# Evicting and clearing two neighbouring PSUM banks with one ScalarE instruction in an adjacency build

## The chip, the cores and the metric

One core of a Trainium2 chip runs the whole program. The metric is device time in microseconds of one execution; the median of three runs of the kernel before is 5025.81 us (5016.26 to 5029.3).

## What is computed

Four graph layers run over 6250 nodes with 64 features and 200000 edges (`src`, `dst`). Each layer sums, for every node, rows of other nodes along its edges:

```
agg = segment_sum(x[src], dst)              # layers 0 to 2, with weights by degree in 0 and 2
x   = layernorm(x + layer(x, agg))
h   = relu(concat(x[src], x[dst]) @ W1 + b1) # layer 3, per edge
x   = layernorm(x + mean over src of (h @ W2 + b2) * sigmoid(gate))
```

The kernel turns the sums of layers 0 to 2 into matrix products with a dense adjacency matrix, which it first builds: entry (source, destination) is the number of edges between the two. Destinations are drawn as 6250 u^2, so low destinations have many edges and high ones few.

## The kernel before, in words

**Order.** The program sorts the edges (up to some 500 us), makes tables of where each piece of the sorted list falls, builds the adjacency matrix and writes it to HBM (551 to 1317 us), runs layers 0 to 2 by reading it back three times, and ends with the per-edge layer from about 2130 us on.

**Strips, windows, items.** The adjacency matrix has 50 strips of 128 source nodes (49 with edges, one of padding), and each strip 14 windows of 448 destinations (`WPT`, `WIN`). The sorted list is cut into chunks of 128 edges. An item is one chunk met with one window: 2262 items, padded to 2272. A strip with edges has 46 items on average; its first window 9.5, its second 4.6, and the last ones 2.1 to 2.3.

**VectorE** (L683, L689) makes for 16 items at a time the one-hot sources (one operation) and for each item the one-hot destinations (128x448), and adds to `hot_ready` after each four. It reuses the place of four items when TensorE is through with the four that stood there 16 items ago (`item_done`).

**TensorE** (L1481 to L1491) runs a loop of 32 items. At its head it loads packed words into registers. Before each group of four items it waits on `evicted` until the bank of the last of the four has been cleared (L1486), and before each eight on `hot_ready`. Each item is a weight load and a matmul of 448 columns that adds into a PSUM bank, one bank for each window, seven banks in turn (`RINGW`).

**ScalarE** (L1246 to L1258) walks through the windows. For each it waits on `item_done` until the window's last item is in, evicts the bank to one of two strip buffers in SBUF (L1254), and then clears the bank of the window before it (L1238 by way of L1258), which adds 1 to `evicted`. The strip's last window is cleared right behind. At a strip's head it loads the windows' ends into registers (L1248) and waits until the strip buffer's last store is out.

**SyncE** stores a strip when its last clear has counted (L1123, L1124). A short VectorE loop behind the build handles entries that are too large for one bf16; it and everything later wait for the build.

Of the kernel before, what the change touches and what calls it, by code (L numbers as in the profile page):

```python
# [8 lines left out]
ACT = mybir.ActivationFunctionType  # L9
# [41 lines left out]
WIN = 448  # L51
WPT = MCOLS // WIN
assert WIN * WPT == MCOLS
WINDOWS = NTP * WPT
RINGW = 7
# [6 lines left out]
HOTS = 16  # L62
# [60 lines left out]
def build_gnn(nc, x_in, src_in, dst_in, w0, b0, u1, v1, w2l, b2l, w1, b1, w2, b2, wg, bg, out):  # L123
# [11 lines left out]
    with ExitStack() as ctx:  # L135
        def sb(name, shape, dt):
            return ctx.enter_context(nc.sbuf_tensor(name, shape, dt))

        def sem(name):
            return ctx.enter_context(nc.semaphore(name))  # L140
# [73 lines left out]
        stage = sb("stage", [P, 2, MCOLS], BF16)  # L214
# [30 lines left out]
        zero_col = sb("zero_col", [P, 1], F32)  # L245
# [48 lines left out]
        ps = ctx.enter_context(nc.psum_tensor("ps", [P, 8, 512], F32))  # L294
# [64 lines left out]
        item_done = sem("item_done")  # L359
        evicted = sem("evicted")  # L360
        strip_out = sem("strip_out")
# [60 lines left out]
        def repeat(col, n):  # L422

            return col.to_broadcast([col.shape[0], n])
# [760 lines left out]
        def _(e):  # L1185
# [19 lines left out]
            for k, n in enumerate(turns):  # L1205
# [6 lines left out]
                for bank in range(4):  # L1212
                    e.wait_ge(turned, 4 * k + bank + 1)
                    r = slice(bank * 512, bank * 512 + 512)
# [22 lines left out]
            def clear(bank):  # L1237
                e.activation(ps[:, bank, 0:WIN], repeat(zero_col[:], WIN), ACT.Copy).then_inc(evicted, 1)  # L1238
# [4 lines left out]
            e.wait_ge(dve, mark["need"])  # L1243
            e.wait_ge(dve, mark["ctl"])
            ends = [e.alloc_register(f"strip_ends{k}") for k in range(WPT // 2)]
            with e.Fori(0, NTP // 2) as r:  # L1246
                for h in range(2):
                    e.load(ends, need_tab[0:1, bass.ds(r * WPT + h * (WPT // 2), WPT // 2)])  # L1248
                    e.wait_ge(stored[h], r * 16 + 16)
                    for v in range(WPT):  # L1250
                        if v % 2 == 0:
                            both = e.snap(ends[v // 2])
                        e.wait_ge(item_done, ((both >> 12 if v % 2 else both) & 4095) + 2 * HOTS)
                        e.activation(stage[:, h, v * WIN:(v + 1) * WIN], ps[:, v % RINGW, 0:WIN], ACT.Copy  # L1254
                                     ).then_inc(strip_out, 1)
                        for u in ([v - 1] if v else []) + ([v] if v == WPT - 1 else []):
                            e.wait_ge(strip_out, r * (2 * WPT) + (h * WPT + u + 1))
                            clear(u % RINGW)  # L1258


            def turn_items(b):
# [10 lines left out]
            for layer in range(3):  # L1272
# [11 lines left out]
                for g in range(EG):  # L1284
                    n, w = layer * EG + g, (min(8 * g + 8, NTP) - 8 * g) * D
# [406 lines left out]
```

## Time and profile before

| what | value |
|---|---|
| median of three runs | 5025.81 us |
| profiled execution, its own time | 5028.49 us |
| its span (first to last instruction) | 5026.8 us |
| the build, first VectorE operation to last clear | 551.4 to 1317.1 us |
| ScalarE evictions L1254 | 700, 557 ns on average |
| ScalarE clears L1238 | 707, 569 ns on average |
| TensorE matmuls L1490 | 2272, 400 ns on average, overlapping |
| VectorE one-hots L689 | 2272, 330 ns on average, overlapping |
| ScalarE clear of seven banks L1268 | 3, 3160 ns on average |

Times in rows are microseconds from the start of the span. PE is TensorE's matmuls, PEld its weight loads, DVE VectorE, ACT ScalarE. An instruction's recorded length overlaps the next one's on its engine, so the distance between starts, not the length, is what an engine spends. "x4" on a row is four instructions in line, the length from the first's start to the last's end; in brackets stands the idle time before them and what the profile puts it down to. PEclk is the granted TensorE clock as a share of full speed.

### The profile page before, as it was taken

The page shows a single profiled execution, that of the slowest core. Times are in us where ns is not written, and L with a number is a line of the kernel's source. Part 1 is how long each engine was busy: PE and PEld are TensorE (multiplying, and loading weights), DVE is VectorE, ACT ScalarE, POOL GpSimd, SP SyncE. Part 2 cuts the span into 40 slices and gives each one's busy share as a digit, 9 for nine tenths or more (in the row PEclk, how much of TensorE's full clock was granted, in tenths as well). Part 3 has the DMA queues.
Part 4 walks back from the last instruction along what each step waited for, and adds up shares of the span by engine and source line. Part 5 has one row for each costly group of instructions (what it writes and reads, how often), then busy time and mean ns, then how long its engine had stood idle before and what let it go on. Part 6 is the DMA issues. An engine that isn't in the chain of part 4 may idle for free.

```text
span 5026.8 us, 126694 instructions
## 1 busy us (share of the span) xinstructions
PE 4044.9 (80%) x39351; PEld 3145.4 (63%) x39352; DVE 2221.5 (44%) x6639; ACT 1759.7 (35%) x3887; POOL 1607.6 (32%) x1778
## 2 busy tenths in 40 slices
PE   7772688888798999957797887998877988888786
PEld 3441344444598989845676665777666766666665
DVE  9998899999604030232222222222222222222224
ACT  7771588888400000122222222222222222222222
POOL 0000100000001010165555555555555555555553
PEclk9885799999899999967767677666767676676766
DMA  1000122222597979611111111111111111111111
GB/s 39 3 2 9 61 102 112 105 102 102 208 344 261 345 267 350 235 39 37 40 39 38 38 39 38 40 40 38 40 37 40 39 39 36 39 40 37 39 39 31
DMA packets 182749, 443.37 MB, mean 88 GB/s; under 512 B 52923, under 2 KB 111555, under 8 KB 176159
## 3 DMA queue, kind: packets, MB, share of 16 engines
q1 hardware_dynamic: 131503, 387.98, 22.3%
q0 software_dynamic: 51040, 53.55, 5.3%
q10 hardware_dynamic: 144, 1.05, 0.1%
q8 instruction: 34, 0.56, 0.0%
q14 instruction: 28, 0.23, 0.0%
HBM read 356.29 MB, written 86.12 MB: 88 GB/s over the span
## 4 chain that ended last, share of the span: by engine, by line
PE 49%; DVE 15%; another core or an unknown queue 10%; issue 10%; ACTq 6%; ACT 4%; DMA 4%; DVEq 1%; POOL 0%; SPq 0%; PEldq 0%; POOLq 0%
PE ps L1519 10%; PE ps L1627 9%; PE ps L1649 8%; DVE x L535 8%; PE ps L1637 7%; PE ps L1624 7%; PE ps L1490 6%; DVE rows L689 4%; DMA rows<-adjacency 4%; ACTq L1325 2%; ACTq L1319 2%; ACTq L1324 2%; ACT stage L1254 1%; PE ps L1409 1%
## 5 line engine op out<-in xcount | busy, mean ns | idle before, releaser
L1048 POOL DMA_INDIRECT x<-b_table,gidx x1568 | 1491.0, 951 | 1291.8 <-ACT x L1327 791.7
L895 DVE TENSOR_TENSOR x<-x,ps 128x256 f32<-128x256 f32 x440 | 185.3, 421 | 1597.0 <-ACT x L1340 1359.2
L1334 ACT ACTIVATE x<-ps,b1col 64x512 f32<-64x512 f32 x440 | 298.7, 679 | 1517.6 <-remote 851.6
L1637 PE MATMUL ps<-w2cat,x 65*128 65x128 f32 x3520 | 687.9, 352 | 103.2 <-ACT x L1334 71.6
L1627 PEld LDWEIGHTS ps<-ident,x 128*64 128x64 f32 x3520 | 604.5, 187 | 231.5 <-issue 196.1
L1649 PE MATMUL ps<-x 128*128 128x65 f32 x3520 | 631.0, 339 | 136.8 <-DVE x L895 100.5
L1627 PE MATMUL ps<-ident,x 128*64 128x128 f32 x3520 | 682.2, 352 | 70.1 <-issue 69.1
L1490 PE MATMUL ps<-rows 128*128 128x448 bf16 x2272 | 617.7, 400 | 147.8 <-DVE rows L689 72.5
L1519 PE MATMUL ps<-x,rows 128*128 x22050 | 689.6, 194 | 50.6 <-DVEq L776 33.1
L1637 PEld LDWEIGHTS ps<-w2cat,x 65*128 65x128 f32 x3520 | 581.8, 249 | 223.7 <-issue 145.0
L1519 PEld LDWEIGHTS ps<-x,rows 128*128 128x128 bf16 x22050 | 671.6, 99 | 68.9 <-issue 59.8
L1649 PEld LDWEIGHTS ps<-x 128*128 128x128 f32 x3520 | 606.0, 259 | 159.9 <-DVE x L895 126.5
L1624 PE MATMUL ps<-x 128*64 128x512 bf16 x1320 | 527.4, 525 | 199.2 <-issue 149.6
L1490 PEld LDWEIGHTS ps<-rows 128*128 128x128 bf16 x2272 | 329.1, 145 | 436.3 <-issue 309.9
L689 DVE TENSOR_SCALAR rows<-iota_c,x 128x448 bf16<-128x448 bf16 x2272 | 579.4, 330 | 25.9 <-PE ps L1490 24.0
L1254 ACT ACTIVATE stage<-ps 128x448 bf16<-128x448 f32 x700 | 387.4, 557 | 119.1 <-PE ps L1490 108.4
L535 DVE TENSOR_TENSOR x<-x 128x512 f32<-128x512 f32 (+2 forms) x570 | 406.0, 770 | 17.7 <-ACT x L1215 12.1
L887 DVE TENSOR_SCALAR x<-iota_f,stage 128x128 f32<-128x128 f32 x1760 | 397.6, 305 | 0.2 <-issue 0.2
L1238 ACT ACTIVATE ps<-zero_col 128x448 f32<-128x448 f32 x707 | 395.4, 569 | 0.0
L1624 PEld LDWEIGHTS ps<-x 128*64 128x64 bf16 x1320 | 136.4, 133 | 335.6 <-issue 254.3
L1327 ACT ACTIVATE x<-x 128x256 f32 x442 | 184.0, 416 | 443.8 <-issue 376.4
L904 DVE TENSOR_TENSOR stage<-stage,ps 128x65 f32 x440 | 98.2, 223 | 434.8 <-issue 173.3
(269 smaller groups left out, 2289.1 us busy)
## 6 DMA issues: line engine op xcount, KB each, us to landing
rows<-adjacency SPq DMA_DIRECT2D x150, 800.0 KB, 6.1
rows<-adjacency SPq DMA_DIRECT2D x150, 768.0 KB, 6.0
adjacency<-stage SPq DMA_DIRECT2D x50, 1568.0 KB, 5.2
x<-src_rows SPq DMA_DIRECT2D x440, 128.0 KB
x<-b_table,gidx POOLq DMA_INDIRECT x1568
key_rows<-x ACTq DMA_DIRECT2D x1, 1024.0 KB, 4.4
b_table<-AGG SPq DMA_DIRECT2D x1, 1024.0 KB, 6.6
out_dram<-X SPq DMA_DIRECT2D x1, 1024.0 KB
```

The costliest lines, as they stand in the source:

```text
L535: ins = e.tensor_tensor(view(b, high, down), view(a, 0, down), view(a, 1, down), op)
L689: ins = e.tensor_scalar(hot_dst[:, k, :], iota_c[:], rel_col[:, bass.ds(i0 + k, 1)], None, ALU.is_equal)
L887: ins = e.tensor_scalar(OS[:, s, j, :], iota_f[:], src_items[:, bass.ds(G * i + j, 1)], None, ALU.is_equal)
L1048: e.indirect_dma_start(out=BGT[:, s, j, :], out_offset=None, in_=b_table, in_offset=bass.IndirectOffsetOnAxis(ap=gidx[:, s * G + j:s * G + ...
L1238: e.activation(ps[:, bank, 0:WIN], repeat(zero_col[:], WIN), ACT.Copy).then_inc(evicted, 1)
L1254: e.activation(stage[:, h, v * WIN:(v + 1) * WIN], ps[:, v % RINGW, 0:WIN], ACT.Copy).then_inc(strip_out, 1)
L1490: e.matmul(psf[:, bass.ds(at_bank, WIN)], hot_src[:, k // HOTS, :, k % HOTS], hot_dst[:, k % HOTS, :], start=False, stop=False, skip_group ...
L1519: ins = e.matmul(acc_ps[:, t, :], rows[:, h, c:c + P], x3[:, bass.ds(2 * pr + h // 2, 1), k * D:(k + 1) * D] .rearrange("p a f -> p (a f)" ...
L1624: e.matmul(ps[0:D, u, :], AT[:, s, k * D:(k + 1) * D], OT[:, u, :], start=(k == 0), stop=False, skip_group_check=True)
L1627: ins = e.matmul(ps[0:D, u, j * P:(j + 1) * P], BT[:, s, j * D:(j + 1) * D], ident[:], start=False, stop=(j == G - 1), skip_group_check=True)
L1637: ins = e.matmul(ps[:, 2 + u, j * P:(j + 1) * P], H[0:D + 1, u, j * P:(j + 1) * P], w2cat[:], start=True, stop=True)
L1649: ins = e.matmul(ps[:, 4 + u, 0:D + 1], OS[:, s, j, :], MG[:, u, j, :], start=(j == 0), stop=(j == G - 1))
```

## The change

The windows of a strip are taken in runs of two neighbouring banks: (0,1), (2,3), (4,5), then 6 alone because bank 6 is the ring's last, then (7,8), (9,10), (11,12), and 13 alone. ScalarE waits for the last item of a run's last window, evicts the run with one instruction (896 columns from two banks to two neighbouring places of the strip buffer), and then clears the run before it with one instruction that adds 2 to `evicted`. TensorE's waits, VectorE's and the stores are as before.

```diff
--- before.py
+++ after.py
@@ -1243,19 +1243,25 @@
             e.wait_ge(dve, mark["need"])
             e.wait_ge(dve, mark["ctl"])
             ends = [e.alloc_register(f"strip_ends{k}") for k in range(WPT // 2)]
+            runs_of = [(v, min(2, RINGW - v % RINGW)) for v in range(WPT) if v % RINGW % 2 == 0]
+
+            def clear_run(v, size):
+                e.activation(ps[:, v % RINGW:v % RINGW + size, 0:WIN], repeat(zero_col[:], size * WIN)
+                             .rearrange("p (a n) -> p a n", a=size), ACT.Copy).then_inc(evicted, size)
+
             with e.Fori(0, NTP // 2) as r:
                 for h in range(2):
                     e.load(ends, need_tab[0:1, bass.ds(r * WPT + h * (WPT // 2), WPT // 2)])
                     e.wait_ge(stored[h], r * 16 + 16)
-                    for v in range(WPT):
-                        if v % 2 == 0:
-                            both = e.snap(ends[v // 2])
-                        e.wait_ge(item_done, ((both >> 12 if v % 2 else both) & 4095) + 2 * HOTS)
-                        e.activation(stage[:, h, v * WIN:(v + 1) * WIN], ps[:, v % RINGW, 0:WIN], ACT.Copy
-                                     ).then_inc(strip_out, 1)
-                        for u in ([v - 1] if v else []) + ([v] if v == WPT - 1 else []):
-                            e.wait_ge(strip_out, r * (2 * WPT) + (h * WPT + u + 1))
-                            clear(u % RINGW)
+                    for n, (v, size) in enumerate(runs_of):
+                        last_v = v + size - 1
+                        both = e.snap(ends[last_v // 2])
+                        e.wait_ge(item_done, ((both >> 12 if last_v % 2 else both) & 4095) + 2 * HOTS)
+                        e.activation(stage[:, h, v * WIN:(v + size) * WIN].rearrange("p (a n) -> p a n", a=size),
+                                     ps[:, v % RINGW:v % RINGW + size, 0:WIN], ACT.Copy).then_inc(strip_out, size)
+                        for u, run in ([runs_of[n - 1]] if n else []) + ([(v, size)] if n == len(runs_of) - 1 else []):
+                            e.wait_ge(strip_out, r * (2 * WPT) + (h * WPT + u + run))
+                            clear_run(u, run)
 
 
             def turn_items(b):
```

## Rows read from the trace of the kernel before

**Rows 1.** Windows: stretch, us; busy PE, PEld, DVE, ACT, POOL; PEclk; DMA share, GB/s.

```profile
551.00:1309.00 758.00, 611.77 (x2256) 326.59 (x2256) 731.59 (x2415) 638.93 (x1390) 0.00 (x0) 0.97 0.25 104
1276.00:1281.00 5.00, 4.42 (x14) 2.20 (x15) 3.09 (x9) 2.81 (x6) 0.00 (x0) 0.66 0.38 161
1281.00:1286.00 5.00, 4.51 (x20) 2.56 (x18) 4.99 (x17) 4.98 (x12) 0.00 (x0) 1.00 0.00 0
```

**Rows 2.** Waits between 551 and 1317 us: total us, times, longest us.

```profile
PE ps L1490 <- ACT ps L1238: 47.6, 41, 2.9
DVE rows L689 <- PE ps L1490: 24.0, 33, 3.5
```

**Rows 3.** Timeline of weight loads, strip 12: start us, length us, engine, line, [idle before].

```profile
744.37 0.80 PEld L1490 LDWEIGHTS ps<-rows 128*128 128x128 bf16 x4 [0.28 <-issue]
746.75 0.80 PEld L1490 LDWEIGHTS ps<-rows 128*128 128x128 bf16 x4 [1.58 <-issue]
747.83 0.81 PEld L1490 LDWEIGHTS ps<-rows 128*128 128x128 bf16 x4 [0.28 <-issue]
749.03 0.82 PEld L1490 LDWEIGHTS ps<-rows 128*128 128x128 bf16 x4 [0.38 <-issue]
750.13 0.83 PEld L1490 LDWEIGHTS ps<-rows 128*128 128x128 bf16 x4 [0.28 <-issue]
751.34 0.82 PEld L1490 LDWEIGHTS ps<-rows 128*128 128x128 bf16 x4 [0.38 <-issue]
752.45 0.82 PEld L1490 LDWEIGHTS ps<-rows 128*128 128x128 bf16 x4 [0.28 <-issue]
```

**Rows 4.** Timeline of VectorE, strip 12: the first operation of 16 items.

```profile
742.01 1.23 DVE L683 TENSOR_TENSOR rows<-aggT,x 128x2048 bf16<-128x2048 bf16 x1
...
747.10 1.22 DVE L683 TENSOR_TENSOR rows<-aggT,x 128x2048 bf16<-128x2048 bf16 x1
```

**Rows 5.** Timeline of ScalarE, strips 11 and 12.

```profile
739.53 1.08 ACT L1238 ACTIVATE ps<-zero_col 128x448 f32<-128x448 f32 x2
...
744.83 0.54 ACT L1254 ACTIVATE stage<-ps 128x448 bf16<-128x448 f32 x1
...
747.42 0.54 ACT L1254 ACTIVATE stage<-ps 128x448 bf16<-128x448 f32 x1 [0.72 <-PE ps L1490]
...
749.22 0.54 ACT L1254 ACTIVATE stage<-ps 128x448 bf16<-128x448 f32 x1
749.64 0.56 ACT L1238 ACTIVATE ps<-zero_col 128x448 f32<-128x448 f32 x1
750.11 0.55 ACT L1254 ACTIVATE stage<-ps 128x448 bf16<-128x448 f32 x1
```

**Rows 6.** Groups by line and form: ScalarE's clear of seven banks.

```profile
L1268 ACT ACTIVATE ps<-zero_col 128x3584 f32<-128x3584 f32 x3 | 9.5, 3160 | 1.0 <-DVE X L833 1.0
```

**Rows 7.** Timeline of ScalarE and weight loads in the last strip.

```profile
1308.67 0.58 ACT L1238 ACTIVATE ps<-zero_col 128x448 f32<-128x448 f32 x1
...
1309.58 0.57 PEld L1490 LDWEIGHTS ps<-rows 128*128 128x128 bf16 x3 [2.74 <-issue]
```

**Rows 8.** Timeline of weight loads, strips 21 and 39.

```profile
885.96 0.79 PEld L1490 LDWEIGHTS ps<-rows 128*128 128x128 bf16 x4 [0.41 <-issue]
...
888.24 0.80 PEld L1490 LDWEIGHTS ps<-rows 128*128 128x128 bf16 x4 [0.38 <-issue]
...
1156.90 0.82 PEld L1490 LDWEIGHTS ps<-rows 128*128 128x128 bf16 x4 [0.29 <-issue]
...
1161.58 0.83 PEld L1490 LDWEIGHTS ps<-rows 128*128 128x128 bf16 x4 [0.39 <-issue]
1162.69 0.79 PEld L1490 LDWEIGHTS ps<-rows 128*128 128x128 bf16 x4 [0.28 <-issue]
```

**Rows 9.** Timeline of ScalarE, strip 39.

```profile
1155.54 0.54 ACT L1254 ACTIVATE stage<-ps 128x448 bf16<-128x448 f32 x1
```

**Rows 10.** Timeline of weight loads, strip 47.

```profile
1276.57 0.80 PEld L1490 LDWEIGHTS ps<-rows 128*128 128x128 bf16 x4 [2.77 <-issue]
```


## The prediction

> **What bounds the kernel now.** I read the page's slices first: only the adjacency build (551 to 1317 us of the span) holds the changed lines, and everything behind it begins when its last clear is done. So I looked for the engine that sets the pace there. In the windows view [rows 1] VectorE is busy 731.59 of 758 us, TensorE 611.77, ScalarE 638.93: none is idle for long, and ScalarE is not the fullest. The table of waits [rows 2] names ScalarE's clears as what ended 47.6 us of TensorE's idle time, and TensorE as what ended 24.0 us of VectorE's. Read alone, the first says that ScalarE holds TensorE up. The order of instructions says otherwise.
>
> Take strip 12 (items 551 to 596 of the list; the windows hold 10, 4, 4, 4, 2, 3, 3, 2, 3, 2, 3, 2, 2, 2 items). TensorE's weight loads come in fours [rows 3]: groups begin 1.08 to 1.21 us apart, and where the loop of 32 items turns (744.37 to 746.75) 2.38 us apart. Eight groups are therefore about 4 x 1.10 + 3 x 1.20 + 2.38 = 10.38 us. VectorE needs 5.09 us for 16 items [rows 4], 10.18 us for the same 32. TensorE's own order of loads, register work and the turn of its loop is the slower of the two by 0.2 us in 10.4, and VectorE waits the difference out. At the turn the bank asked for had long been cleared: the group at 746.75 needs window 6 of the strip, and its bank, the second of two clears in 1.08 us from 739.53, was free at 740.61 [rows 5]. So most of the 47.6 us are TensorE's loop turns with ScalarE's name on them, and ScalarE is off the path. What it must not do is clear a bank late: TensorE has no speed to spare with which to win such a delay back.
>
> **What the change removes.** Of 28 ScalarE instructions a strip 12 go: six pairs of evictions and six pairs of clears. One eviction of 448 columns takes 0.54 us [rows 5], a clear of 3584 columns 3.16 us [rows 6], so a column costs 2.62 us / 3136 = 0.835 ns and 448 more columns 0.374 us. Neighbours start 0.42 (eviction to clear) and 0.47 us (clear to eviction) apart [rows 5]; without the columns' 0.374 that leaves 0.05 and 0.10 us that a merge saves, 0.15 us for each pair of pairs, 0.9 us a strip, about 45 us of ScalarE time over 50 strips. It lies beside TensorE's 15 us a strip and is worth nothing as long as ScalarE is not the bound.
>
> **What it adds: lateness.** Before, window v is cleared after window v+1 has been evicted. Afterwards a pair (v, v+1) is cleared after the pair behind it has been evicted, thus after window v+3 is done, and by instructions that run longer. With seven banks TensorE had five windows of room (v+2 to v+6); for the first window of a pair it now has three, two or less since a group of four items waits for the bank of its last item. The pieces: pair eviction to pair clear 0.42 + 0.37 = 0.80 us, pair clear to next eviction 0.47 + 0.37 = 0.84, a pair clear lasts 0.57 + 0.37 = 0.94, and from the end of a clear to the matmul that waited 0.33 us at 1309.25 [rows 7]; I take 0.25, since the load's own record starts later than the wait ends. Windows 3 and 5 of strip 12 end with the first item of the group loaded at 744.37 and the second of that at 746.75, and their evictions begin at 744.83 and 747.42 [rows 3, 5]: an item at place p of a group loaded at s can be evicted from s + 0.45 + 0.22p on.
>
> Strip 12, by [rows 3, 5]:
> - Eviction of (2,3) when window 3 can go, 744.83; clear of (0,1) from 745.63.
> - Eviction of (4,5) when window 5 can go, 747.42; clear of (2,3) from 748.22 to 749.16, seen at 749.41. The group at 749.04 ends in window 9 and needs window 2's bank: 0.37 us late.
> - ScalarE is free at 749.06; eviction of 6, clear of (4,5) from 749.48 to 750.42, seen at 750.67. The group at 750.14, now 750.51, needs window 4's bank: 0.16 more, together 0.53.
> - Eviction of (7,8) at 750.32 (ScalarE busy until then), clear of 6 from 751.12 to 751.69, seen at 751.94. The group at 751.35, now 751.88: 0.06 more.
> - Window 10 can go at 750.13 + 0.45 + 0.44 + 0.53 = 751.55, ScalarE is free at 751.59; eviction of (9,10), clear of (7,8) from 752.39 to 753.33, seen at 753.58. The group at 752.46, now 753.05, opens strip 13 and needs window 7's bank: 0.53 more, in sum 1.12 us.
>
> Windows 0 to 6 of the next strip hold 29 items, so nothing is late there and the sum starts anew, shifted. How much a strip loses depends on where the loop turn falls, for the turn hides a late clear. Low end: strip 21, whose turn comes ahead of window 8. Window 10 can go at 885.96 + 0.45 + 0.22 = 886.63, clear of (7,8) from 887.43 to 888.37, seen 888.62 against 888.25 [rows 8]: 0.37 us. High end: strip 39. Window 3 is evicted at 1155.54 [rows 9], clear of (0,1) ends 1157.28, seen 1157.53 against 1156.91: 0.62; then window 10 can go at 1161.58 + 0.45 + 0.62 = 1162.65, clear of (7,8) ends 1164.39, seen 1164.64 against 1162.70 + 0.62 = 1163.32: 1.32 more, 1.94 in all [rows 8]. Going through eleven strips so (12, 13, 20, 21, 29, 30, 36, 39 to 42) gives 0.4 to 1.9, on average 1.0, near strip 12. I take 1.0.
>
> **The sum.** 49 strips with edges x 1.0 = +49 us; bounds 18 and 95. The last strip, of one item a window, is bound by ScalarE: merging saves 0.9 us there and the rougher ring costs about as much; 0, between -2 and +2. The store of a strip waits for its last clear and lands within the next strip; nothing is queued behind it that the build needs. The wait on window 1 in place of window 0 at a strip's head falls in ScalarE's idle time. If a pair instruction cost two whole singles (1.09 us in place of 0.92), each late clear would be 0.3 us later, +65 us in all; if it cost no more than one single, strip 12 would lose nothing and strip 39 about 0.5, some 0.2 us a strip, +10. The profiled execution took 5028.49 us (span 5026.8 and 1.7 around it): 5077. The median of the runs is 2.7 us lower, so **5075 us**.
>
> The Trainium skill, Perfetto Trace Analysis, section Optimizing Scalar/DVE Operations, says both things: grouping into larger operations helps an engine that is saturated, and where it isn't but causes bubbles elsewhere, breaking instructions up lets work be done sooner. By its first half this is the faster rival below (5002 us), by its second half the change goes the wrong way; ScalarE's 638.93 of 758 us in the trace put it under the second.
>
> **Rivals.**
> *Faster, ScalarE was the bound.* If the 47.6 us were real waits for clears, fewer and larger instructions would shorten them, decided at the last windows of each strip, where two items of TensorE's take less time than ScalarE's 0.89 us a window. For it: the table of waits. Against it: the loop turns. VectorE, the next engine, can give back no more than its 24.0 us of idle [rows 2]: 5002 us. Chance 0.08.
> *No change: the late clears are swallowed.* After a wait TensorE would run groups at four matmuls of 0.22 us, 0.88, instead of 1.1 to 1.2, and win 0.5 us back in two groups. For it: 20 matmuls in 4.51 us busy right after the stall of 1276 to 1281 [rows 1]. Against it: there the loads had queued up while TensorE ran slow; a wait at the head of a group stops the queue itself. Time 5026 to 5041. Chance 0.17.
> *Much slower: the clock falls too.* In 1276 to 1281, behind a turn at which the loads stood still for 2.77 us [rows 10], the granted clock was 0.66, between the levels of 1.2 and 2.4 GHz, and a matmul took 4.42/14 = 0.32 us instead of 4.51/20 = 0.23 [rows 1]. A late clear beside a loop turn makes the usual idle of 1.58 us [rows 3] longer. Ten matmuls of 0.09 us more in some 40 strips are +36 us: 5111. Against it: most late clears add 0.4 to 0.6 us to a gap of 0.3. Chance 0.13. The Trainium skill, TensorE: Matmul & The Clock Gate, section on psum-queue depth-cycling, reports just that: short idles between groups that cycle through banks made the clock swing; the build's 0.97 before shows little of it.
>
> **Chances.** Forecast 0.62 (own range 5055 to 5095), the three rivals 0.08, 0.17 and 0.13. What a measurement of this kernel can tell from no change is about 0.3%, 15 us. Faster 0.08, same 0.17, slower 0.75. The range for eight in ten leaves out the faster case, most of the unchanged one and the far end of the clock's: 5030 to 5115.
>
> **What would show it.** 400 evictions and 407 clears, pairs at 0.92 and 0.94 us, ScalarE's busy time in the build down by some 110 us; the build about 49 us longer; groups that need windows 9, 11 and the next strip's 0 starting 0.25 us after a pair clear ends, a pattern absent now; granted clock still near 0.97; stages behind the build unchanged in length. The prediction is wrong if TensorE's groups keep their 10.4 us for 32 items, or if the build gets longer with no group waiting on a clear.

## The result and the profile after

The changed kernel takes 5091.34 us (median of 10 runs, 5076.98 to 5102.6); the kernel before, beside it, 5017.14 us (10 runs, 4989.57 to 5037.54). The ratio is 1.0144 with a 95% interval of 1.0122 to 1.0167: slower by 74 us where 49 was forecast, inside the range.

The profiled execution takes 5098.67 us, 70.2 more than that of before. The windows view shows where (same columns as [rows 1]). First the changed kernel's build and what follows it:

```profile
550.00:1377.00 827.00, 626.12 (x2273) 329.33 (x2273) 750.47 (x2417) 603.69 (x807) 0.00 (x0) 0.95 0.23 95
1377.00:5096.90 3719.90, 3072.75 (x34446) 2612.08 (x34446) 995.87 (x3452) 809.83 (x1880) 1579.32 (x1727) 0.75 0.32 96
```

Then the same two stretches of the kernel before:

```profile
551.00:1317.10 766.10, 618.11 (x2273) 329.16 (x2273) 732.90 (x2417) 646.93 (x1408) 0.00 (x0) 0.96 0.25 103
1317.10:5026.80 3709.70, 3093.62 (x34446) 2630.05 (x34446) 995.10 (x3452) 804.76 (x1879) 1571.33 (x1727) 0.75 0.32 96
```

From the first VectorE operation to the end of the last clear the build went from 765.7 to 826.7 us, +61.0. ScalarE is busy for 43 us less in it and TensorE does the same 2272 matmuls. The other 10 us lie behind the build, in code that is the same in both kernels; executions of the kernel before differ among themselves by 48 us, so I put no cause to them.

ScalarE's groups by form in the changed kernel, and the waits of the build (total us, times, longest us), which answer to [rows 2]:

```profile
L1249 ACT ACTIVATE ps<-zero_col 128x896 f32<-128x896 f32 x300 | 276.8, 923 | 0.0
L1260 ACT ACTIVATE stage<-ps 128x896 bf16<-128x896 f32 x300 | 275.2, 918 | 221.4 <-PE ps L1496 218.6 <-issue 0.7
L1249 ACT ACTIVATE ps<-zero_col 128x448 f32<-128x448 f32 x100 | 55.5, 555 | 0.0
L1260 ACT ACTIVATE stage<-ps 128x448 bf16<-128x448 f32 x100 | 54.3, 543 | 1.9 <-PE ps L1496 1.8
```

```profile
ACT stage L1260 <- PE ps L1496: 220.4, 152, 6.1
PE ps L1496 <- DVE rows L689: 92.1, 87, 4.6
PE ps L1496 <- ACT ps L1249: 79.4, 109, 3.8
DVE rows L689 <- PE ps L1496: 57.8, 110, 4.4
```

The change does what it says: 300 pairs and 100 singles of each kind, pairs at 0.92 us. ScalarE now waits 220 us for TensorE, and TensorE waits for ScalarE 109 times instead of 41. That table can lay a loop turn on ScalarE's name, so I matched each group of four items with the clear it needs. A group counts as waiting when its first matmul starts within 0.45 us of that clear's end. In the 49 strips with edges 3 groups waited before and 134 wait now. By the window of their last item, 36 of them open the next strip with its window 0, 24 are at window 7, 26 at 9, 16 at 11, 21 at 13, 11 at others. A group's gap is the time from the last matmul's start of the group ahead to its own first one's; what a gap has more than the same group's in the kernel before is extra. With the last strip's, 137 waiting groups away from a loop turn hold 55.7 us of extra gap; all other groups together hold 0.1, and the gaps at the 70 loop turns are 131.3 us in sum against 131.6. The last 5 us lie inside groups, where more matmuls started over 0.3 us apart (133 against 104), as they do at the lower clock.

Strip 12 once more, weight loads (answering to [rows 3]) and ScalarE (answering to [rows 5]) in the changed kernel:

```profile
757.90 0.79 PEld L1496 LDWEIGHTS ps<-rows 128*128 128x128 bf16 x4 [0.32 <-issue]
760.53 0.79 PEld L1496 LDWEIGHTS ps<-rows 128*128 128x128 bf16 x4 [1.84 <-issue]
761.66 0.79 PEld L1496 LDWEIGHTS ps<-rows 128*128 128x128 bf16 x4 [0.33 <-issue]
763.32 0.79 PEld L1496 LDWEIGHTS ps<-rows 128*128 128x128 bf16 x4 [0.88 <-issue]
764.52 0.79 PEld L1496 LDWEIGHTS ps<-rows 128*128 128x128 bf16 x4 [0.41 <-issue]
765.86 0.80 PEld L1496 LDWEIGHTS ps<-rows 128*128 128x128 bf16 x4 [0.55 <-issue]
767.43 0.80 PEld L1496 LDWEIGHTS ps<-rows 128*128 128x128 bf16 x4 [0.77 <-issue]
768.61 0.36 PEld L1496 LDWEIGHTS ps<-rows 128*128 128x128 bf16 x2 [0.38 <-issue]
```

```profile
758.41 0.92 ACT L1260 ACTIVATE stage<-ps 128x896 bf16<-128x896 f32 x1 [1.39 <-PE ps L1496]
759.23 0.91 ACT L1249 ACTIVATE ps<-zero_col 128x896 f32<-128x896 f32 x1
761.27 0.92 ACT L1260 ACTIVATE stage<-ps 128x896 bf16<-128x896 f32 x1 [1.13 <-PE ps L1496]
762.08 0.91 ACT L1249 ACTIVATE ps<-zero_col 128x896 f32<-128x896 f32 x1
762.92 0.53 ACT L1260 ACTIVATE stage<-ps 128x448 bf16<-128x448 f32 x1
763.35 0.92 ACT L1249 ACTIVATE ps<-zero_col 128x896 f32<-128x896 f32 x1
764.18 0.92 ACT L1260 ACTIVATE stage<-ps 128x896 bf16<-128x896 f32 x1
764.98 0.56 ACT L1249 ACTIVATE ps<-zero_col 128x448 f32<-128x448 f32 x1
765.47 0.92 ACT L1260 ACTIVATE stage<-ps 128x896 bf16<-128x896 f32 x1
766.29 0.91 ACT L1249 ACTIVATE ps<-zero_col 128x896 f32<-128x896 f32 x1
```

The pair (4,5) is evicted at 761.27; only then, at 762.08, the pair (2,3) is cleared, until 762.99, and the group that ends in window 9 loads at 763.32, after 0.88 us of standing still where [rows 3] has 0.38. The clear that ends at 764.27 lets the group at 764.52 go, that of 765.54 the one at 765.86, and the one of (7,8), 767.20, the group at 767.43.

### The profile page after: what moved, and what is told of

It reads as the page before. It is cut to its first block, busy times and chain, and to the rows that moved or that the text cites. A ratio compares the mean times of both kernels' runs of the same rounds, so it can differ in the third digit from the quotient of the medians.

```text
span 5096.9 us, 125494 instructions
## 1 busy us (share of the span) xinstructions
PE 4029.8 (79%) x39351; PEld 3124.7 (61%) x39352; DVE 2239.7 (44%) x6639; ACT 1721.1 (34%) x3287; POOL 1615.7 (32%) x1778
## 4 chain that ended last, share of the span: by engine, by line
PE 46%; DVE 15%; issue 12%; another core or an unknown queue 11%; ACTq 6%; DMA 4%; ACT 4%; DVEq 1%; POOL 1%; SPq 0%; POOLq 0%; PEldq 0%
PE ps L1525 10%; PE ps L1633 8%; DVE x L535 8%; PE ps L1643 7%; PE ps L1655 7%; PE ps L1630 7%; PE ps L1496 5%; DVE rows L689 4%; DMA rows<-adjacency 4%; ACTq L1325 2%; ACTq L1331 2%; ACTq L1330 1%; ACT ps L1249 1%; ACT x L1346 1%
## 5 line engine op out<-in xcount | busy, mean ns | idle before, releaser
L1048 POOL DMA_INDIRECT x<-b_table,gidx x1568 | 1498.3, 956 | 1290.4 <-ACT x L1333 810.8
L689 DVE TENSOR_SCALAR rows<-iota_c,x 128x448 bf16<-128x448 bf16 x2272 | 592.9, 332 | 67.4 <-PE ps L1496 57.8
L1260 ACT ACTIVATE stage<-ps 128x896 bf16<-128x896 f32 (+1 forms) x400 | 329.5, 824 | 223.3 <-PE ps L1496 220.4
L1249 ACT ACTIVATE ps<-zero_col 128x896 f32<-128x896 f32 (+1 forms) x400 | 327.6, 831 | 0.0
```

Source lines behind the costliest of these rows:

```text
L689: ins = e.tensor_scalar(hot_dst[:, k, :], iota_c[:], rel_col[:, bass.ds(i0 + k, 1)], None, ALU.is_equal)
L1048: e.indirect_dma_start(out=BGT[:, s, j, :], out_offset=None, in_=b_table, in_offset=bass.IndirectOffsetOnAxis(ap=gidx[:, s * G + j:s * G + ...
L1249: e.activation(ps[:, v % RINGW:v % RINGW + size, 0:WIN], repeat(zero_col[:], size * WIN) .rearrange("p (a n) -> p a n", a=size), ACT.Copy) ...
L1260: e.activation(stage[:, h, v * WIN:(v + size) * WIN].rearrange("p (a n) -> p a n", a=size), ps[:, v % RINGW:v % RINGW + size, 0:WIN], ACT. ...
```

## The experiments

Theory A is the prediction's: the first bank of a pair is cleared late. Rival B: the two-bank instructions cost TensorE something by themselves. The eight kernels ran on two other chips, on which the kernel before takes 5094 and 5095 us; so times are given as ratios to it there, and the build's length, first VectorE operation to end of last clear, is the finer measure (765.7 us before, 826.7 after the change). It is read from one profiled execution of each kernel, and from the kernel before only on the first chip; three of the eight came to 765.9 to 767.3 us on the other two.

**The same instructions, cleared at once.** Each run is cleared right behind its own eviction.

```diff
-for u, run in ([runs_of[n - 1]] if n else []) + ([(v, size)] if n == len(runs_of) - 1 else []):
+for u, run in [(v, size)]:
```

> The changed kernel, but a run is cleared right behind its own eviction and not behind the next run's. The same 16 instructions a strip, of the same sizes. Theory A (late clears: the first bank of a pair is cleared only when the pair behind it is done and evicted): a pair's banks are now free 0.92 + 0.94 us and some 0.1 of waiting after window v+1 is done, instead of after window v+3 is done; worked through strip 12 no group is late. The build goes from 826.7 us back to 766 to 776, the time to within 0.2% of the kernel before, and the pairs keep their 0.92 us. Rival B (the two-bank instructions themselves hold TensorE up, by their length or by reading two banks beside the one being written): the instructions are unchanged, so the build stays within 10 us of 827.

Measured: build 784.7 us, ratio 1.005 (1.0027 to 1.0074), pairs at 0.90 and 0.92 us. With all its two-bank instructions kept, the build gets 42 of 61 us back, so these are not B's; the late pairs below settle the rest. But 784.7 is above the 766 to 776 expected, and 53 groups still wait, 30 of them at a strip's opening. ScalarE's rows in strip 12 of this kernel show why:

```profile
752.44 0.92 ACT L1260 ACTIVATE stage<-ps 128x896 bf16<-128x896 f32 x1
753.44 0.92 ACT L1249 ACTIVATE ps<-zero_col 128x896 f32<-128x896 f32 x1
754.30 0.90 ACT L1260 ACTIVATE stage<-ps 128x896 bf16<-128x896 f32 x1
755.29 0.92 ACT L1249 ACTIVATE ps<-zero_col 128x896 f32<-128x896 f32 x1
756.14 0.90 ACT L1260 ACTIVATE stage<-ps 128x896 bf16<-128x896 f32 x1
```

From an eviction to its own clear 0.99 us pass instead of 0.80, because the clear must wait until the eviction has ended. A pair takes 1.85 us instead of 1.64, ScalarE falls behind along the strip (its last eviction starts 2.6 us after the window is done, median, in the kernel before 1.6), and window 7's bank, whose pair is also evicted and cleared by the longer instructions, is late for the next strip's opening.

**The same order, single instructions.** Both banks of a run are evicted, then both of the run before cleared, each by its own instruction.

```diff
+for w in range(v, v + size):
+    ...
+    e.activation(stage[:, h, w * WIN:(w + 1) * WIN], ps[:, w % RINGW, 0:WIN], ACT.Copy).then_inc(strip_out, 1)
+for u, run in ...:
+    for w in range(u, u + run):
+        e.wait_ge(strip_out, r * (2 * WPT) + (h * WPT + w + 1))
+        clear(w % RINGW)
```

> The changed kernel's order with the old instructions: each bank is evicted and cleared by an instruction of its own (28 a strip), but both banks of a run are cleared only after both windows of the next run are evicted. Theory A: lateness without longer instructions. In strip 12 the groups that need window 13 and the next strip's 0 come late by 0.47 and 0.21 us, 0.68 instead of 1.12; the build is 20 to 40 us longer than before (786 to 806). Rival B (the two-bank instructions cost it): no such instruction is left, so the build is within 5 us of 766.

Measured: build 791.1 us, ratio 1.0041 (1.0012 to 1.007), 96 waiting groups, 38 of them at a strip's opening, 18 each at windows 9 and 13. Order alone, with no two-bank instruction, costs 25 us.

**Order and the longer evictions.** Evictions in pairs, clears one by one.

```diff
-clear_run(u, run)
+for w in range(u, u + run):
+    clear(w % RINGW)
```

> Half of the change: evictions in pairs, in the changed kernel's order, but each bank cleared by an instruction of its own (22 a strip). Theory A: the clear of a pair's first bank ends 0.37 us earlier than with pair clears, while ScalarE needs more time per pair; strip 12 comes to about 0.95 us late instead of 1.12, so the build lies between the singles in pair order (791) and the whole change (827): 800 to 822. Rival B (a cost of its own in each two-bank instruction): half of 61 us, 796, with no more groups waiting on clears than in the singles.

Measured: build 810.8 us, ratio 1.0113 (1.0046 to 1.0181), 134 waiting groups. With the one before and the whole change this makes a ladder: order +25, longer evictions +20, longer clears +16, together 61. Each step delays the clear, and each adds waiting or lengthens it.

**Two pairs where the banks are not needed soon, two where they are.** The lists of runs:

```diff
+runs_of = [(0, 1), (1, 1), (2, 1), (3, 1), (4, 1), (5, 1), (6, 1), (7, 1), (8, 1), (9, 2), (11, 2), (13, 1)]  # late pairs
+runs_of = [(0, 1), (1, 1), (2, 1), (3, 1), (4, 1), (5, 1), (6, 1), (7, 2), (9, 2), (11, 1), (12, 1), (13, 1)]  # mid pairs
```

> Only the pairs (9,10) and (11,12) are merged, the other windows are evicted and cleared singly (24 instructions a strip). Theory A: the banks of windows 9 to 12 are next needed by windows 2 to 5 of the next strip, behind its long windows 0 and 1, so no group waits; build 766 within 4 us, time the same within 0.3%. Rival B: two of six pairs, a third of 61 us, so +20.

> Only the pairs (7,8) and (9,10) are merged (24 instructions a strip, as many as with the late pairs). Theory A: window 7's bank is cleared only when window 10 is done and evicted, and the next strip's window 0 waits for it: 0.55 us in strip 12, 0.37 in strip 21, 1.3 in strip 39; build 20 to 40 us longer (786 to 806), and all waiting groups are those that open a strip. Rival B: a third of 61 us, +20 and spread over the groups that need other windows too.

Measured: late pairs 766.5 us, 3 waiting groups, ratio 1.002 (0.9995 to 1.0045); mid pairs 794.0 us, 53 waiting groups, 36 of them at a strip's opening, ratio 1.0049 (1.0033 to 1.0066). The two kernels have the same 24 instructions a strip and the same two-bank forms. So instructions of two banks cost nothing that shows by themselves, and B is out. What sets the price is how soon the bank is asked for: window 7's is cleared when window 10 is done and evicted, and then only windows 11 to 13, of some two items each, lie ahead of the next strip's window 0, which needs it; the banks of 9 to 12 are needed behind the next strip's 14 items of windows 0 and 1. Not all waits lay where I had put them: 17 groups at window 13 wait too, for window 6's bank, which is now cleared behind the eviction of (7,8).

**ScalarE relieved in the kernel before.** Clears of half a bank; the other half keeps its old sums, so the adjacency is wrong and only the time counts.

```diff
-e.activation(ps[:, bank, 0:WIN], repeat(zero_col[:], WIN), ACT.Copy).then_inc(evicted, 1)
+e.activation(ps[:, bank, 0:WIN // 2], repeat(zero_col[:], WIN // 2), ACT.Copy).then_inc(evicted, 1)
```

> The kernel before with clears of 224 columns instead of 448, so half of each bank keeps its old sums and the adjacency is wrong. ScalarE saves 0.187 us a window, 131 us over the build. Theory A (ScalarE is off the path before): build 766 within 4 us, the waits that the table lays on ScalarE's clears stay near 40 to 50 us, since they are turns of TensorE's loop. Rival C (ScalarE's clears do bound the build): the waits go and the build loses up to 24 us, 742.

Measured: build 765.9 us, ratio 1.0005 (0.9964 to 1.0045). ScalarE's clears and evictions in the build fell from 792 to 647 us in summed lengths and its waits for TensorE rose to 234.7, and nothing was won. The waits that the table lays on ScalarE stayed, though no group of the 49 strips started within 0.45 us of its clear:

```profile
ACT stage L1254 <- PE ps L1490: 234.7, 226, 5.4
PE ps L1490 <- ACT ps L1238: 45.1, 37, 3.4
```

So most of the 47.6 us of [rows 2] were not waits for clears: in the kernel before 39.3 of them lie at loop turns, 1.6 at heads of other groups, and 6.6 in the last strip, where TensorE does wait. The forecast's first rival has nothing to win in the strips with edges.

**Fewer loop turns.** TensorE's loop body has 64 items, 35 turns and a tail of 32; once with single banks, once with the change.

```diff
-with e.Fori(0, NI // HOTS // 2) as r:
-    e.load(packed, pack_tab[0:1, bass.ds(r * (2 * HOTS // PACK), 2 * HOTS // PACK)])
-    for k in range(2 * HOTS):
+TURN = 2
+def add_items(r, count):
+    e.load(packed[0:count // PACK], pack_tab[0:1, bass.ds(r * (2 * HOTS // PACK), count // PACK)])
+    for k in range(count):
         ...
+whole = NI // HOTS // 2 // TURN
+with e.Fori(0, whole) as rr:
+    add_items(rr * TURN, TURN * 2 * HOTS)
+if NI // HOTS // 2 % TURN:
+    add_items(whole * TURN, NI // HOTS // 2 % TURN * 2 * HOTS)
```

> The kernel before with TensorE's loop turning every 64 items instead of 32 (35 turns and a tail of 32 items written out). Theory A (TensorE's own issue, with a turn of 1.68 us in place of a gap of 0.45, sets the pace): 35 turns less are worth 43 us to TensorE, and VectorE's 5.07 us for 16 items, 720 us in all, becomes the floor; build 735 to 748, VectorE's waits on TensorE nearly gone. Rival D (VectorE or ScalarE is the bound already): build 762 to 766.

Measured: build 767.3 us, ratio 1.0007 (0.9977 to 1.0038). This misses theory A's 735 to 748 and lies beside rival D's 762 to 766: half the turns brought nothing. Weight loads of this kernel between two turns:

```profile
712.87 0.79 PEld L1493 LDWEIGHTS ps<-rows 128*128 128x128 bf16 x4 [0.88 <-issue]
...
717.94 0.82 PEld L1493 LDWEIGHTS ps<-rows 128*128 128x128 bf16 x4 [0.89 <-issue]
...
724.24 0.87 PEld L1493 LDWEIGHTS ps<-rows 128*128 128x128 bf16 x4 [2.08 <-issue]
```

Between turns TensorE now catches VectorE up and takes its pace, 5.07 us for 16 items (712.87 to 717.94). But the turn grew: the loads stand still for 2.08 us instead of 1.58 [rows 3], and over all 35 turns the gap is 91.4 us, 2.61 each, against 131.6 for 70, 1.88 each. 64 items take 21.2 us (median) in place of two times 10.40. What in the turn lengthens (loading 16 registers, the jump, or fetching the longer body) was not tried and stays open.

> The changed kernel with TensorE's loop turning every 64 items. Theory A: the late clears stay, and fewer turns hide fewer of them; but TensorE now has about 0.3 us in 10 over VectorE and can win some back. Build 785 to 810, that is 40 to 60 us over the loop of 64 with single banks. Rival E (the loss came from late clears meeting loop turns and pulling the clock down): less than 25 us over the loop of 64 with single banks.

Measured: build 817.7 us, 50.4 over the loop of 64 with single banks, ratio 1.0115 (1.0039 to 1.0191), 149 waiting groups. The difference is as theory A has it, the absolute length is not, since the base did not move. Of the 50.4 us, 38 lie between groups and 12 inside them. The builds of the two loops of 64, with single banks and with the change:

```profile
549.60:1317.00 767.40, 618.38 (x2273) 329.61 (x2273) 729.27 (x2417) 644.99 (x1408) 0.00 (x0) 0.96 0.25 103
549.70:1367.40 817.70, 632.15 (x2273) 330.81 (x2273) 738.33 (x2417) 602.72 (x807) 0.00 (x0) 0.92 0.23 96
```

Rival E's upper end was 25 us, and the 38 between groups alone are above it, so the clock is not the main cause. But it is a larger part here than in the change itself: the granted clock is 0.92 in place of 0.96, and 12 us lie inside groups where the change has 5. How much TensorE won back by its room over VectorE can't be told from this pair.

No kernel here is faster than the one before.

## Why the prediction was right, and where it was off

**What bounds the build.** That ScalarE is off the path held (half clears: 0.2 us). The part on TensorE held only halfway. By the rows its order of loads with a turn each 32 items is the slower one by 0.2 us in 10.4, but VectorE's 720 us stand so close behind that a faster TensorE has little to gain. What I drew from it for the loop of 64 (735 to 748 us) was wrong, by the longer turn and by VectorE's pace, so no experiment shows by itself that TensorE and not VectorE sets the pace before.

**What the change removes.** Sized right. Pair eviction to clear took 0.81 us (median; 0.80 worked out) and clear to next eviction 0.84, as worked out; the pairs lasted 0.92 each (0.92 and 0.94). ScalarE's busy time fell by 43 us where 45 were worked out. The sign of some 110 us added up recorded lengths, which overlap; these fell by 127. It was worth nothing, as forecast.

**What it adds.** The mechanism is shown: the extra time of the gaps lies in the groups that wait for a clear, the ladder adds up to the change, and moving two pairs moves the waits. In strip 12 the four late groups, forecast 0.37, 0.16, 0.06 and 0.53 us late, came 0.46, 0.10, 0.13 and 0.46 late. From a clear's end to the waiting matmul the median was 0.27 us (0.25 taken). The signs named windows 9, 11 and the next strip's 0; windows 7 and 13, which only the working of strips 39 and 12 has, make up 45 of the 134 waits.

**The step that was mis-sized** is the 1.0 us a strip. The 49 strips lost 58.7 us, 1.2 each, and the last strip, put at 0 with 2 us either way, lost 2.3. Strip 12 lost 1.46 (1.12 forecast; 0.28 of it at a turn that had nothing to do with a clear), strip 21 0.52 (0.37), strip 39 2.77 (1.94). The choice of eleven strips is not to blame: these lost 1.17 on average. Carried through all 49 strips, the same working gives 0.92 a strip, 45 us. In the 27 strips where neither trace shows the lower clock it gives 20.4 us and 24.3 were lost; in the 10 where only the changed kernel's does, 13.4 and 19.1. So it was short in both, and most where the clock fell. Strip 39 shows what the working left out: it kept TensorE's pace after a wait as it was before. Its weight loads in the changed kernel:

```profile
1202.03 0.81 PEld L1496 LDWEIGHTS ps<-rows 128*128 128x128 bf16 x4 [0.92 <-issue]
1204.36 0.94 PEld L1496 LDWEIGHTS ps<-rows 128*128 128x128 bf16 x4 [1.52 <-issue]
1205.50 0.17 PEld L1496 LDWEIGHTS ps<-rows 128*128 128x128 bf16 x1 [0.21 <-issue]
1205.87 0.17 PEld L1496 LDWEIGHTS ps<-rows 128*128 128x128 bf16 x1 [0.21 <-issue]
...
1209.90 0.82 PEld L1496 LDWEIGHTS ps<-rows 128*128 128x128 bf16 x4 [1.88 <-issue]
```

```profile
1203.00:1210.00 7.00, 4.25 (x14) 1.99 (x13) 5.57 (x18) 4.80 (x7) 0.00 (x0) 0.76 0.00 0
```

The first view has a wait of 0.92 us one group ahead of a turn of 1.52. The second begins just ahead of that turn: the granted clock is 0.76 over these 7 us, a mix of 2.4 and 1.2 GHz. Around the same turn of the kernel before it was 1.00:

```profile
1158.00:1165.00 7.00, 5.39 (x20) 2.88 (x20) 7.00 (x26) 6.31 (x15) 0.00 (x0) 1.00 0.00 0
```

In the changed kernel loads come 0.37 us apart instead of 0.2, which makes the two groups that follow the turn's first 0.67 us later; bank 7 is cleared later for it, and the strip's opening group stands still for 1.88 us.

That is what the third rival warned of, in a smaller size: over the build 5 us lie inside groups, and what that delays comes on top, where 36 were priced; the build's mean clock fell only from 0.96 to 0.95. That late clears beside a turn bring the clock down is not shown. Away from the first and the last strip the trace has 11 stretches at the lower clock before, all at loop turns and none with a wait one group ahead, and 16 after; of the changed kernel's 20 turns with such a wait 5 have one, of the other 49 turns 10, and one stretch lies away from a turn. Why there are more of them stays open. The Trainium skill (TensorE: Matmul & The Clock Gate, A second HAM failure mode: psum-queue depth-cycling) reports that frequent short idles between groups that cycle through PSUM banks made the clock swing between its levels. Here 131 more waiting groups went with a mean clock of 0.95 in place of 0.96, which agrees in direction.

**The other rivals.** Late clears are not swallowed: behind a waiting group the next starts at the usual 1.1 to 1.2 us (767.43 and 768.61 above), and even where TensorE has room over VectorE 38 us of gaps stay. The Trainium skill (Perfetto Trace Analysis, Optimizing Scalar/DVE Operations) says that where an engine isn't saturated but causes bubbles on others, breaking up its instructions may let work be done sooner. This case agrees, seen from the other side: grouping cost 61 us, 36 of them by longer instructions and 25 by the order that came with the pairs, and halving an instruction that made no bubbles won nothing.

The remaining 13 of the 74 us between the medians (10 of the 70 between the profiles) were neither forecast nor explained.

## What to carry to other kernels

A merged instruction on a ring of buffers saves its fixed cost on the engine that issues it, here 0.05 to 0.10 us, and delays the release of its first buffer, here from the end of window v+1 to the end of window v+3. Before merging, count for each buffer how much work the producer has until it asks for that buffer again; merge only where that is long (pairs (9,10) and (11,12) cost 0.8 us of build, nothing that shows) or not at all when the issuing engine isn't the bound. A table that names an engine as releaser is checked against the time at which it released: of 47.6 us here, 39.3 were a loop's own turns.

## What the runs showed of the hardware beyond what was expected

- A loop turn of TensorE's got longer with its body: a mean gap of 1.88 us each 32 items, 2.61 each 64; doubling the body changed the build by 1.6 us in 766.
- A clear that waits for the eviction just ahead on its own engine starts 0.99 us after a 896-column eviction's start instead of 0.80: the overlap of neighbours on ScalarE is worth 0.19 us, more than the 0.05 that merging saves at the same place.
